# Attention and routing turns of a fused transformer block: a new order of the steps on three engines, the square root on ScalarE, and normalised rows written by two engines

## The chip, the cores and the metric

The kernel runs on one core of a Trainium2 chip. A core has TensorE (PE in the profile, with its weight loads as PEld), VectorE (DVE), ScalarE (ACT), GpSimd (POOL) and SyncE (SP), each with its own instruction queue, and they wait for each other through semaphores. The metric is the device time of one execution in microseconds, as a median of several.

## The reference

For 16 samples the block makes a sequence of 528 rows of 192 numbers (16 image patches and 512 text positions), adds a landmark attention over them, and then adds a soft mixture of 64 experts:

```
h = concat(patches(x) @ W.T + b, layernorm(sum of five embeddings and two time codes))
h = h + attention(layernorm(h))        # 12 heads of 16, 64 landmarks
h = h + experts(layernorm(h))

attention: attn1 = softmax(q @ k_landmarks.T); out = attn1 @ (pinv(attn2) @ (attn3 @ v)) @ w_proj.T + b_proj
experts:   xn = l2norm(x); logits = xn @ phin
           d = softmax(logits over rows); c = softmax(logits over experts)
           xs = d.T @ xn; ys = expert_mlp(xs); y = c @ ys
```

Layernorm followed by l2norm is here one scale and one shift for each row: the row's mean is taken off and the result is divided by the square root of 192 times its variance.

## The kernel before, in words

The program runs in blocks, one after the other: embedding and projections, landmark attention, the pseudo-inverse, then the function `attention` (about 835 to 1312 us of the profile), then the experts, then the combination. Only `attention` is touched.

`attention` is a software pipeline over the 16 samples. One turn `i` works on three samples: the *front* of sample i+1 (scores against the landmarks, softmax, transposes of the probabilities, products with the values), the *tail* of sample i (output projection, residual sum into `hw`, row statistics, normalised rows `xn`, their transposes `xnT`, router logits `lgT`) and the *router* of sample i-1 (softmax over rows and over experts, the weighted sums `xs`, the stores). Turn 0 has no router part, turns 1 to 14 are the loop, turn 15 has no front, turn 16 only the router part.

The rows of a sample are cut into five tiles: in the front, tile 0 is the 16 image rows and tiles 1 to 4 are 128 rows each; in the tail, tiles 0 to 3 are the text and tile 4 the image rows.

The steps of one turn, by engine, in the order before. Within one engine this order is fixed by the `turn` functions:

- TensorE: scores 0 and 1; `tail0(i, 0)` (projections proj0, proj1); scores 2; `tail0(i, 1)` (proj2); probs 0 (transposes of the probabilities, L1446); scores 3; `tail3` (transposes rt, rt_img, L1525); probs 1; scores 4; probs 2; `tail4` part 0; probs 3; `tail4` part 1 (xs, L1537); probs 4; `tail5` (transposes xsT and eCT, L1548 to L1551); the three outputs (L1461, L1471); `tail1` (transposes of xn, L1499); `tail2` (logits, L1512, L1517).
- VectorE: `tail2` (maximum of the logits, L1816, the first step of a turn); for each tile `front(k)` (maximum L1742 and difference L1743); `tail0(i, 0)` behind front 1 and `tail0(i, 1)` behind front 2 (sums into `hw`, L1768 and L1772); `tail3` behind front 3 (L1823 to L1827); `tail4` behind front 4 (L1832 to L1837); `statistics` (L1789 to L1795); `norms_begin` and `norms` (L1800 to L1810, with the inverse root by an integer seed of two steps and three Newton rounds of three steps each, in L148 to L156); `tail5` (L1843, L1847); `out_img` (L1755, L1758); `tail1` (xnT out of PSUM, L1782); `out` 0 and 1.
- ScalarE: the exponential of the logits (L1652); for each tile `exps(k)` (L1629) and `evac(k)` (probabilities out of PSUM, L1624); among them `tail3` (rt out of PSUM), `tail4` (exponential for the softmax over experts, L1662), `tail4_xs`, `tail5` (eCT into `CT`); `tail0` (all five tiles of `xn`, L1642); `out` (logarithm L1680 and exponential L1683 for the reciprocal of the denominators); `tail2` (logits out of PSUM).
- GpSimd, in this order in its loop: `values` (L1390), `residual` (copies `hw` into `h`, L1401 and L1402, when proj1 and proj2 have been read), `keys` (L1379 and L1380, when scores 4 are done).

All transposed probabilities pass through one PSUM slot, T, so probs k+1 waits for `evac(k)`. The products of the tail and router share the one-bank slots R0 and R1 in the order of the list `AT_TAIL`: the claim of a product waits until the product ahead of it in the same slot has been read.

Of the kernel before, what the change touches and what calls it, by code (L numbers as in the profile page):

```python
# [1277 lines left out]
AT_FRONT = [(f"scores{k}", f"S{k % 2}") if q == 0 else (f"probs{k}", "T") for k in range(TT + 1) for q in range(2)]  # L1278
AT_FRONT += [("outA", "T"), ("out_img", "I"), ("outB", "O")]

AT_ROUTER = ("rt", "rt_img", "xs", "xsT", "eCT")
AT_TAIL = [("proj0", "R0"), ("proj1", "R1"), ("proj2", "R0"), ("rt", "R1"), ("rt_img", "R0"), ("xs", "R1"), ("xsT", "R0"), ("eCT", "R1")]
AT_TAIL += [("xnT0", "R0"), ("xnT1", "R1"), ("lgT", "R0"), ("lgT_img", "R1")]
AT_DVE, AT_GP = 38, 3
TILES = TT + 1


def attention(nc, c, t, sb, sem):
# [44 lines left out]
    cleared = sem("at_cleared")  # L1333
    shifted, exp_in = sem("at_shifted"), sem("at_exp_in")
    h_in, den_in, ln_in = sem("at_h_in"), sem("at_den_in"), sem("at_ln_in")
    normed, xn_in = sem("at_normed"), sem("at_xn_in")
    names = ("d_shift", "eD_in", "c_shift", "eC_in", "eC_scaled", "d_scale")
    d_shift, eD_in, c_shift, eC_in, eC_scaled, d_scale = (sem("at_" + n) for n in names)
    dve_done, gp_done, c_stored = sem("at_dve"), sem("at_gp"), sem("at_c_stored")
# [6 lines left out]
    with nc.Block() as block:  # L1346
# [74 lines left out]
        def _(te):  # L1421
# [53 lines left out]
            def tail0(b, part):  # L1475

                for product in ("outA", "out_img", "outB"):
                    F_.wait_free(te, product, b)
                for k in ((4, 0, 1), (2, 3))[part]:
                    n, c0 = tiles[k]  # L1480
                    product = "proj0" if k == 4 else f"proj{1 + k // 2}"
                    lo = H * (k % 2) if k < 4 else 0
                    if k in (4, 0, 2):
                        R_.claim(te, product, b)
                    nc.tensor.matmul(one(product)[0:n, lo:lo + H], oA[:, c0:c0 + n], c.wprojT[:, 0, :], start=True, stop=False)
                    last = nc.tensor.matmul(one(product)[0:n, lo:lo + H], oB[:, c0:c0 + n], c.wprojT[0:M + 1, 1, :],
                                            start=False, stop=True)
                    if k in (4, 1, 3):
                        last.then_inc(R_.full(product), 1)

            def tail1(b):
                te.wait_ge(xn_in, b + 1)
                for half in range(2):
                    product = f"xnT{half}"
                    R_.claim(te, product, b)
                    for k in range(2):
                        for e in range(2):
                            at = 2 * P * e + P * k
                            last = nc.tensor.transpose(one(product)[0:K2, at:at + P], xn[:, 2 * half + k, K2 * e:K2 * e + K2], c.ident)  # L1499
                    if half:  # L1500
                        for e in range(2):
                            last = nc.tensor.transpose(corner[:, P * e:P * e + P], xn[:, TT, K2 * e:K2 * e + K2], c.ident)
                    last.then_inc(R_.full(product), 1)
# [50 lines left out]
            def skip(*products, i):  # L1554

                for product in products:
                    R_.claim(te, product, i)
                    te.sem_inc(R_.full(product), 1)
                    te.sem_inc(R_.free(product), 1)

            def turn(i, front=True, tail=True, router=True):

                if front:
                    scores(0, i + 1)
                    scores(1, i + 1)
                if tail:
                    tail0(i, 0)
                else:
                    skip("proj0", "proj1", "proj2", i=i)
                if front:  # L1570
                    scores(2, i + 1)
                if tail:
                    tail0(i, 1)
                if front:
                    probs(0, i + 1)
                    scores(3, i + 1)
                if router:
                    tail3(i - 1)
                if front:
                    probs(1, i + 1)  # L1580
                    scores(4, i + 1)
                    probs(2, i + 1)
                if router:
                    tail4(i - 1, 0)
                if front:
                    probs(3, i + 1)
                if router:
                    tail4(i - 1, 1)
                if front:
                    probs(4, i + 1)  # L1590
                if router:
                    tail5(i - 1)
                else:
                    skip(*AT_ROUTER, i=i)
                if front:
                    out(0, i + 1)
                    out(1, i + 1)
                    out_img(i + 1)
                if tail:
                    tail1(i)  # L1600
                else:
                    skip("xnT0", "xnT1", "lgT", "lgT_img", i=i)
                if tail:
                    tail2(i)
# [17 lines left out]
        def _(sc):  # L1622
# [3 lines left out]
            def exps(k, b):  # L1626
                n = chunks[k][1]
                sc.wait_ge(shifted, ONE + b * TILES + (k + 1))
                nc.scalar.activation(e1[0:n, k, :], e1[0:n, k, :], ACT.Exp).then_inc(exp_in, 1)  # L1629
# [7 lines left out]

            def tail0(b):

                sc.wait_ge(normed, b + 1)  # L1640
                for k, (n, c0) in enumerate(tiles):
                    ins = nc.scalar.activation(xn[0:n, k, :], hw[0:n, k, :], ACT.Identity, bias=shift[0:n, k:k + 1], scale=rn[0:n, k:k + 1])  # L1642
                ins.then_inc(xn_in, 1)

            def tail2(b):
                for product, c0, n in (("lgT", NI, S), ("lgT_img", 0, NI)):
# [38 lines left out]
            def turn(i, front=True, tail=True, router=True):  # L1685

                if router:
                    tail3_exp(i - 1)
                if front:
                    exps(0, i + 1)  # L1690
                    exps(1, i + 1)
                    evac(0, i + 1)
                if router:
                    tail3(i - 1)
                if front:
                    exps(2, i + 1)
                    evac(1, i + 1)
                    exps(3, i + 1)
                    evac(2, i + 1)
                if router:  # L1700
                    tail4(i - 1)
                if front:
                    exps(4, i + 1)
                    evac(3, i + 1)
                if router:
                    tail4_xs(i - 1)
                if front:
                    evac(4, i + 1)
                if router:
                    tail5(i - 1)  # L1710
                if tail:
                    if router:
                        R_.wait_full(sc, "xs", i)
                    tail0(i)
                if front:
                    out(i + 1)
                if tail:
                    tail2(i)
# [11 lines left out]
        def _(ve):  # L1730
# [64 lines left out]
                    ch(nc.vector.bn_aggr(mv[0:n, k, :], stats[0:n, k, :]))  # L1795
                ch.wait()

            def norms_begin(b):

                ch.link(nc.vector.tensor_scalar(t1[:], mv[:, :, 1], 1e-24, 1e-29, ALU.mult, ALU.add))  # L1800
                ch.link(nc.vector.scalar_tensor_tensor(v192[:], mv[:, :, 1], float(H), t1[:], ALU.mult, ALU.max))
                for j in range(2):
                    rsqrt_step(nc, ch, rn[:], t1[:], v192[:], j)

            def norms(b):

                for j in range(2, RSQRT_STEPS):
                    rsqrt_step(nc, ch, rn[:], t1[:], v192[:], j)
                ch.wait()
                nc.vector.scalar_tensor_tensor(shift[:], mv[:, :, 0], -1.0, rn[:], ALU.mult, ALU.mult).then_inc(normed, 1)  # L1810

            def tail2(b):

# [36 lines left out]
            def turn(i, front_=True, tail=True, router=True):  # L1850

                if router:
                    tail2(i - 1)
                if front_:
                    front(0, i + 1)
                    front(1, i + 1)
                if tail:
                    tail0(i, 0)
                if front_:
                    front(2, i + 1)  # L1860
                if tail:
                    tail0(i, 1)
                if front_:
                    front(3, i + 1)
                if router:
                    tail3(i - 1)
                if front_:
                    front(4, i + 1)
                if router:
                    tail4(i - 1)  # L1870
                if tail:
                    statistics(i)
                    norms_begin(i)
                    norms(i)
                if router:
                    tail5(i - 1)
                if front_:
                    out_img(i + 1)
                if tail:
                    tail1(i)  # L1880
                if front_:
                    out(0, i + 1)
                    out(1, i + 1)
# [284 lines left out]
```

## Time and profile before

| what | value |
|---|---|
| median of 3 runs | 1529.59 us (1527.49 to 1534.92) |
| the profiled execution's own time | 1528.45 us |
| its span in the profile | 1526.4 us |
| PE busy over the span | 1229.5 us (81%) |
| DVE busy over the span | 1018.1 us (67%) |
| ACT busy over the span | 733.5 us (48%) |
| POOL busy over the span | 466.0 us (31%) |

The span is the part of the execution that the trace covers; the 2.05 us beyond it lie around it. Busy shares are averages over blocks with different limits, so they do not tell what bounds a turn of `attention`; the timelines of one turn do.

### The profile page before, as it was taken

How to read it: one execution, taken by the hardware profiler on the slowest of the kernel's cores; microseconds unless marked ns; L12 is line 12 of the kernel's file. 1: busy time of each engine (PE TensorE's matmuls, PEld its weight loads, DVE VectorE, ACT ScalarE, POOL GpSimd, SP SyncE). 2: the span in 40 equal slices, each digit the busy share in tenths (PEclk: the TensorE clock that was granted, in tenths of full speed). 3: DMA queues.
4: the chain of work that ended last, by engine and by line, in shares of the span. 5: the costliest groups of instructions: out<-in, count | busy, mean ns of one | idle time of the engine just before them, and what ended most of it. 6: DMA issues, size and time to landing. Idle time of an engine off the chain costs nothing. (4 is left out here: it accounts for less than half of the span.)

```text
span 1526.4 us, 36953 instructions
## 1 busy us (share of the span) xinstructions
PE 1229.5 (81%) x13672; PEld 884.9 (58%) x13672; DVE 1018.1 (67%) x2744; ACT 733.5 (48%) x1566; POOL 466.0 (31%) x528
## 2 busy tenths in 40 slices
PE   5119889879898889799998889898899886666775
PEld 3106667656676667599998445555556554333334
DVE  4847888879897876476655578878888886111115
ACT  2125667657676665354444455555555554201100
POOL 2367776667776660022200110111111100000000
PEclk9657999999999999899998899999999999798888
DMA  5012223222222220100000400000100000599997
GB/s 107 22 42 72 71 69 91 62 61 68 72 70 74 79 61 20 41 4 24 24 24 18 158 19 18 32 21 18 32 21 25 27 19 7 206 422 424 422 422 261
DMA packets 53189, 142.22 MB, mean 93 GB/s; under 512 B 8225, under 2 KB 30150, under 8 KB 48966
## 3 DMA queue, kind: packets, MB, share of 16 engines
q1 hardware_dynamic: 34902, 112.22, 19.5%
q0 software_dynamic: 12288, 25.18, 6.6%
q10 hardware_dynamic: 5920, 3.64, 0.8%
q8 instruction: 65, 1.06, 0.3%
q14 instruction: 14, 0.11, 0.0%
HBM read 118.94 MB, written 22.07 MB: 92 GB/s over the span
## 5 line engine op out<-in xcount | busy, mean ns | idle before, releaser
L701 PE MATMUL psum<-lm_k,lm_ql 128*128 128x64 f32 (+1 forms) x384 | 124.8, 457 | 30.1 <-ACT lm_p L890 30.1
L680 PE MATMUL psum<-lm_hnT,late_room 96*128 96x288 f32 (+1 forms) x384 | 105.4, 419 | 18.4 <-ACT lm_hnT L807 18.4
L701 PEld LDWEIGHTS psum<-lm_k,lm_ql 128*128 128x128 f32 x384 | 70.1, 205 | 84.4 <-issue 84.4
L890 ACT ACTIVATE lm_p<-psum,lm_small 128x576 f32<-128x576 f32 x96 | 70.9, 739 | 74.3 <-DVE lm_small L1012 72.8
L1446 PE MATMUL psum<-const,at_e 128*128 128x128 f32 x480 | 71.2, 286 | 36.5 <-ACT at_p1T L1624 32.4
L1629 ACT ACTIVATE at_e<-at_e 128x768 f32<-128x768 f32 (+1 forms) x80 | 67.0, 837 | 67.4 <-DVE at_e L1743 67.4
L680 PEld LDWEIGHTS psum<-lm_hnT,late_room 96*128 96x128 f32 x384 | 71.4, 196 | 34.7 <-issue 20.4
L2036 DVE COPY ex_hT<-psum 128x768 f32<-128x768 f32 x16 | 15.3, 958 | 110.4 <-PE psum L2003 110.4
L1742 DVE TENSOR_REDUCE at_neg<-psum 128x12 f32<-128x768 f32 (+1 forms) x80 | 75.8, 947 | 19.0 <-PE psum L1437 12.9
L1208 PE MATMUL psum<-pi_r,pi_q 64*64 64x80 f32 (+1 forms) x2304 | 83.9, 226 | 4.4 <-DVE pi_r L1260 4.3
L1227 ACT ACTIVATE pi_q<-psum 128x480 f32<-128x480 f32 x96 | 54.8, 571 | 65.8 <-PE psum L1201 65.8
L1012 DVE TENSOR_REDUCE lm_small<-psum 128x1 f32<-128x576 f32 x96 | 72.4, 755 | 21.0 <-PE psum L701 20.0
L1446 PEld LDWEIGHTS psum<-const,at_e 128*128 128x128 f32 x480 | 54.9, 144 | 54.2 <-ACT at_p1T L1624 44.6
L2026 ACT ACTIVATE ex_hs<-psum 128x768 f32<-128x768 f32 x16 | 13.0, 811 | 151.1 <-PE psum L1992 151.1
L1208 PEld LDWEIGHTS psum<-pi_r,pi_q 64*64 64x64 f32 x2304 | 80.1, 133 | 6.2 <-DVE pi_r L1260 6.2
L1624 ACT ACTIVATE at_p1T<-psum 128x256 f32<-128x256 f32 (+3 forms) x160 | 60.0, 426 | 48.9 <-PE psum L1446 48.9
L258 POOL DMA_INDIRECT got<-in_L_txt_npi_table,idx_b x64 | 71.6, 1119 | 23.3 <-issue 23.3
L1743 DVE TENSOR_TENSOR at_e<-psum,at_neg 128x768 f32<-128x768 f32 (+1 forms) x80 | 76.4, 955 | 2.8
L1401 POOL COPY h<-at_hw 128x768 f32 (+1 forms) x16 | 13.2, 823 | 200.2 <-DVE at_hw L1772 200.2
L258 POOL DMA_INDIRECT got<-modal_seg_table,idx_b x64 | 67.7, 1058 | 19.5 <-issue 19.5
L258 POOL DMA_INDIRECT got<-in_L_txt_word_table,idx_b x64 | 66.2, 1034 | 21.1 <-issue 18.6
L258 POOL DMA_INDIRECT got<-in_L_txt_posi_table,idx_b x64 | 63.2, 987 | 22.7 <-issue 22.7
(298 smaller groups left out, 3206.3 us busy)
## 6 DMA issues: line engine op xcount, KB each, us to landing
ex_w<-in_L_ffn_w SPq DMA_DIRECT2D x32, 2304.0 KB, 18.2
q_rows<-lm_q SPq DMA_DIRECT2D x16, 528.0 KB, 3.3
at_qb<-q_rows SPq DMA_DIRECT2D x16, 528.0 KB, 3.4
attn_rows<-lm_x SPq DMA_DIRECT2D x16, 192.0 KB, 3.4
pi_x_in<-attn_rows SPq DMA_DIRECT2D x16, 192.0 KB, 2.6
out<-h SPq DMA_DIRECT2D x16, 192.0 KB, 2.5
out<-h ACTq DMA_DIRECT2D x16, 192.0 KB, 2.5
router_rows<-at_CT SPq DMA_DIRECT2D x16, 132.0 KB, 2.3
```

The source lines that it names most:

```text
L258: gp.indirect_dma_start(out=c.got[:, k, r, :], out_offset=None, in_=t[table] if table else c.pair_dram, in_offset=bass.IndirectOffsetOnAxi ...
L680: last = nc.tensor.matmul(ps[:, bank(product), 0:width], c.wT[:, e, lo:lo + P], hnT[:, e, c0:c0 + width], start=(e == 0), stop=(e == 1))
L701: last = nc.tensor.matmul(ps[:, bank(f"sim3_{p}") + c0 // 512, 0:n], ql[:, 2 * p:2 * p + 2, :], src[:, c0:c0 + n], start=True, stop=True)
L890: nc.scalar.activation(p3[:, p % 3, :], src, ACT.Exp, bias=small[:, 3, p:p + 1], accum_out=small[:, 4, p:p + 1]).then_inc(exp3, 1)
L1012: nc.vector.tensor_reduce(small[:, 3, p:p + 1], src, AX.X, ALU.max, negate=True).then_inc(max3, 1)
L1208: last = nc.tensor.matmul(bb[s][at, p, lo:EV], q[at, s, p, 0:M], r[at, s, p, lo:EV], start=True, stop=True)
L1227: nc.scalar.activation(q[:, s], a[s], ACT.Copy).then_inc(q_in[s], 1)
L1446: last = nc.tensor.transpose(out[:, P * p:P * p + P], e1[:, k, HW * p:HW * p + HW], c.ident)
L1624: return nc.scalar.activation(dst, src, ACT.Copy, scale=scale)
L1629: nc.scalar.activation(e1[0:n, k, :], e1[0:n, k, :], ACT.Exp).then_inc(exp_in, 1)
L1742: ch.link(nc.vector.tensor_reduce(neg[0:n, k % 2, :], src, AX.X, ALU.max, negate=True))
L1743: nc.vector.tensor_tensor(e1[0:n, k, :].rearrange("p (h m) -> p h m", m=M), src, neg[0:n, k % 2, :].unsqueeze(2).to_broadcast([n, NH, M]), ...
```

## The change

The steps of a turn get another order. On TensorE scores 3 follow scores 2 directly, the router's transposes stand ahead of probs 1, and the second part of the projections (proj2) stands behind scores 4; VectorE and ScalarE follow. ScalarE makes the inverse root as exp(-0.5 ln v) in `roots`, which takes the place of the seed and of two of the three Newton rounds; one round stays on VectorE. Of the five tiles of `xn`, ScalarE writes the first two and VectorE the other three in `normalise`. Two counting semaphores, `by_dve` and `by_act`, take the place of `normed` and `xn_in`, and TensorE's `tail1` waits for each half apart.

```
-AT_TAIL = [("proj0", "R0"), ("proj1", "R1"), ("proj2", "R0"), ("rt", "R1"), ("rt_img", "R0"), ("xs", "R1"), ("xsT", "R0"), ("eCT", "R1")]
+AT_TAIL = [("proj0", "R0"), ("proj1", "R1"), ("rt", "R1"), ("rt_img", "R0"), ("proj2", "R0"), ("xs", "R1"), ("xsT", "R0"), ("eCT", "R1")]
...
+    NORM_DVE, NORM_ACT = ("varied", "shifts", "rest normed"), ("logged", "rooted", "first two normed")
...
             def tail1(b):
-                te.wait_ge(xn_in, b + 1)
                 for half in range(2):
+                    if half:
+                        te.wait_ge(by_dve, norm_step(b, "rest normed"))
+                    else:
+                        te.wait_ge(by_act, norm_step(b, "first two normed"))
...
                 if front:
                     scores(2, i + 1)
-                if tail:
-                    tail0(i, 1)
-                if front:
+                    scores(3, i + 1)
                     probs(0, i + 1)
-                    scores(3, i + 1)
                 if router:
                     tail3(i - 1)
...
                 if front:
                     probs(1, i + 1)
                     scores(4, i + 1)
+                if tail:
+                    tail0(i, 1)
...
+                if front:
                     probs(2, i + 1)
...
             def tail0(b):
-                sc.wait_ge(normed, b + 1)
-                for k, (n, c0) in enumerate(tiles):
-                    ins = nc.scalar.activation(xn[0:n, k, :], hw[0:n, k, :], ACT.Identity, bias=shift[0:n, k:k + 1], scale=rn[0:n, k:k + 1])
-                ins.then_inc(xn_in, 1)
+                sc.wait_ge(by_dve, norm_step(b, "shifts"))
+                for k in range(2):
+                    ins = nc.scalar.activation(xn[:, k, :], hw[:, k, :], ACT.Identity, bias=shift[:, k:k + 1], scale=rn[:, k:k + 1])
+                ins.then_inc(by_act, 1)
+
+            def roots(b):
+
+                sc.wait_ge(by_dve, norm_step(b, "varied"))
+                nc.scalar.activation(rn[:], v192[:], ACT.Ln).then_inc(by_act, 1)
+                sc.wait_ge(by_act, norm_step(b, "logged"))
+                nc.scalar.activation(rn[:], rn[:], ACT.Exp, scale=-0.5).then_inc(by_act, 1)
...
+                if front:
+                    exps(2, i + 1)
                 if router:
                     tail3(i - 1)
                 if front:
-                    exps(2, i + 1)
                     evac(1, i + 1)
                     exps(3, i + 1)
-                    evac(2, i + 1)
                 if router:
                     tail4(i - 1)
                 if front:
+                    evac(2, i + 1)
                     exps(4, i + 1)
...
                 if tail:
+                    roots(i)
                     if router:
                         R_.wait_full(sc, "xs", i)
                     tail0(i)
...
             def norms(b):
 
                 ch.link(nc.vector.tensor_scalar(t1[:], mv[:, :, 1], 1e-24, 1e-29, ALU.mult, ALU.add))
-                ch.link(nc.vector.scalar_tensor_tensor(v192[:], mv[:, :, 1], float(H), t1[:], ALU.mult, ALU.max))
+                nc.vector.scalar_tensor_tensor(v192[:], mv[:, :, 1], float(H), t1[:], ALU.mult, ALU.max).then_inc(by_dve, 1)
+                ve.wait_ge(by_act, norm_step(b, "rooted"))
+                for j in range(2, 5):
                     rsqrt_step(nc, ch, rn[:], t1[:], v192[:], j)
                 ch.wait()
...
+            def normalise(b):
+
+                ve.wait_ge(by_dve, norm_step(b, "shifts"))
+                for k in (2, 3, 4):
+                    n = tiles[k][0]
+                    ins = nc.vector.tensor_scalar(xn[0:n, k, :], hw[0:n, k, :], rn[0:n, k:k + 1], shift[0:n, k:k + 1], ALU.mult, ALU.add)
+                ins.then_inc(by_dve, 1)
...
                     front(2, i + 1)
-                if tail:
-                    tail0(i, 1)
-                if front_:
                     front(3, i + 1)
                 if router:
                     tail3(i - 1)
                 if front_:
                     front(4, i + 1)
+                if tail:
+                    tail0(i, 1)
                 if router:
                     tail4(i - 1)
                 if tail:
                     statistics(i)
-                    norms_begin(i)
                     norms(i)
+                    if router:
+                        R_.wait_full(ve, "xs", i)
+                    normalise(i)
                 if router:
                     tail5(i - 1)
```

## Rows read from the trace of the kernel before

**Rows 1.** Two turns by window (x instructions, then clock), and the turn's first step, L1816.

```profile
1058.04:1085.92 27.88, 23.61 (x174) 15.32 (x173) 23.28 (x62) 15.93 (x34) 3.68 (x6) 1.00 0.08 25
1085.92:1113.80 27.88, 25.29 (x174) 15.61 (x173) 23.28 (x62) 15.93 (x34) 3.68 (x6) 0.94 0.08 24
...
L1816 DVE TENSOR_REDUCE at_dstat<-at_rT x16: 702/703/704, 890.7 to 1301.2; 128x1 f32<-128x528 f32 x16
```

**Rows 2.** Timeline of VectorE in that first turn: start, us, operation, [idle before <- releaser].

```profile
1065.24 0.55 DVE L1772 TENSOR_TENSOR at_hw<-psum,h 128x384 f32<-128x384 f32 x1
1066.60 0.96 DVE L1742 TENSOR_REDUCE at_neg<-psum 128x12 f32<-128x768 f32 x1 [0.81 <-PE psum L1437]
...
1068.58 0.16 DVE L1823 RECIPROCAL at_dstat<-at_dstat 64x1 f32<-64x1 f32 x1
...
1069.34 1.30 DVE L1826 TENSOR_TENSOR at_eC<-at_rt,at_negC 128x256 f32<-128x256 f32 x1
...
1071.26 0.94 DVE L1742 TENSOR_REDUCE at_neg<-psum 128x12 f32<-128x768 f32 x1
...
1076.34 0.17 DVE L1800 TENSOR_SCALAR at_t<-at_mv 128x5 f32<-128x5 f32 x1
...
1078.96 0.17 DVE L1810 SCALAR_TENSOR_TENSOR at_shift<-at_mv,at_rn 128x5 f32<-128x5 f32 x1
...
1079.98 0.36 DVE L1755 RECIPROCAL at_rden_img<-psum 128x16 f32<-128x16 f32 x2
...
1082.32 0.69 DVE L1782 COPY at_xnT<-psum 96x512 f32<-96x512 f32 x1 [1.70 <-PE psum L1499]
```

**Rows 3.** Timeline of TensorE in the same turn.

```profile
1063.17 0.59 PE L1485 MATMUL psum<-wprojT,at_oA 128*128 128x192 f32 x2
...
1069.36 0.87 PE L1446 MATMUL psum<-const,at_e 128*128 128x128 f32 x6 [0.48 <-ACT at_p1T L1624]
...
1071.29 0.87 PE L1446 MATMUL psum<-const,at_e 128*128 128x128 f32 x6
...
1074.88 0.88 PE L1446 MATMUL psum<-const,at_e 128*128 128x128 f32 x6 [1.79 <-ACT at_p1T L1624]
...
1081.64 1.07 PE L1499 MATMUL psum<-const,at_xn 128*96 128x128 f32 x8 [1.79 <-ACT at_xn L1642]
```

**Rows 4.** Timeline of ScalarE in the same turn.

```profile
1073.22 0.84 ACT L1629 ACTIVATE at_e<-at_e 128x768 f32<-128x768 f32 x1 [1.30 <-DVE at_e L1743]
1073.97 0.85 ACT L1624 ACTIVATE at_p1T<-psum 128x512 f32<-128x512 f32 x2
...
1077.02 0.59 ACT L1624 ACTIVATE at_CT<-psum 64x512 f32<-64x512 f32 x1 [0.35 <-PE psum L1551]
1079.22 2.29 ACT L1642 ACTIVATE at_xn<-at_hw,at_shift,at_rn 128x192 f32<-128x192 f32 x5 [1.61 <-DVE at_shift L1810]
```

**Rows 5.** Timeline of GpSimd in the same turn.

```profile
1065.97 0.82 POOL L1401 COPY h<-at_hw 128x768 f32 x1 [13.10 <-DVE at_hw L1772]
...
1069.08 1.27 POOL L1379 TENSOR_TENSOR at_kl<-const,landk 128x512 f32<-128x512 f32 x1 [1.77 <-PE psum L1437]
1070.53 0.73 POOL L1380 TENSOR_TENSOR at_kl<-const,landk 128x256 f32<-128x256 f32 x1 [0.17 <-POOL at_kl L1379]
```

**Rows 6.** Timeline of VectorE in turn 14, whose GpSimd queue holds no keys.

```profile
1263.77 0.16 DVE L1823 RECIPROCAL at_dstat<-at_dstat 64x1 f32<-64x1 f32 x1
...
1265.01 0.94 DVE L1742 TENSOR_REDUCE at_neg<-psum 128x12 f32<-128x768 f32 x1
```

**Rows 7.** Lines elsewhere in the kernel: ns min/median/max, first and last start.

```profile
L822 ACT ACTIVATE lm_lnv<-lm_mv,lm_eps x32: 287/297/305, 77.7 to 594.3; 128x4 f32<-128x4 f32 x32
...
L824 ACT ACTIVATE lm_rstd<-lm_lnv x32: 205/205/206, 78.1 to 594.6; 128x4 f32<-128x4 f32 x32
...
L519 DVE TENSOR_SCALAR hn_img<-h_img,mv_i,rstd_i x16: 360/361/366, 50.4 to 54.7; 16x192 f32<-16x192 f32 x16
```

**Rows 8.** ScalarE's table loads in the experts' loop, in the page's costliest lines of ScalarE.

```profile
L2026 ACT ACT_TABLE_LOAD x8 | 10.3, 1283 | 3.0 <-PEq L1346 2.8
```

More of the change, by code:

```diff
@@ L1279 @@
 AT_FRONT += [("outA", "T"), ("out_img", "I"), ("outB", "O")]
-AT_ROUTER = ("rt", "rt_img", "xs", "xsT", "eCT")
-AT_TAIL = [("proj0", "R0"), ("proj1", "R1"), ("proj2", "R0"), ("rt", "R1"), ("rt_img", "R0"), ("xs", "R1"), ("xsT", "R0"), ("eCT", "R1")]
+AT_TAIL = [("proj0", "R0"), ("proj1", "R1"), ("rt", "R1"), ("rt_img", "R0"), ("proj2", "R0"), ("xs", "R1"), ("xsT", "R0"), ("eCT", "R1")]
 AT_TAIL += [("xnT0", "R0"), ("xnT1", "R1"), ("lgT", "R0"), ("lgT_img", "R1")]
-AT_DVE, AT_GP = 38, 3
+AT_DVE, AT_GP = 29, 3
 TILES = TT + 1
@@ L1335, in attention, with norm_step @@
     h_in, den_in, ln_in = sem("at_h_in"), sem("at_den_in"), sem("at_ln_in")
-    normed, xn_in = sem("at_normed"), sem("at_xn_in")
+    by_dve, by_act = sem("at_norms_by_dve"), sem("at_norms_by_act")
+    NORM_DVE, NORM_ACT = ("varied", "shifts", "rest normed"), ("logged", "rooted", "first two normed")
+    def norm_step(b, step):
+        steps = NORM_DVE if step in NORM_DVE else NORM_ACT
+        return 3 * b + steps.index(step) + 1
     names = ("d_shift", "eD_in", "c_shift", "eC_in", "eC_scaled", "d_scale")
@@ L1568, in turn @@
                 else:
-                    skip("proj0", "proj1", "proj2", i=i)
+                    skip("proj0", "proj1", i=i)
                 if front:
                     scores(2, i + 1)
-                if tail:
-                    tail0(i, 1)
-                if front:
+                    scores(3, i + 1)
                     probs(0, i + 1)
-                    scores(3, i + 1)
                 if router:
                     tail3(i - 1)
+                else:
+                    skip("rt", "rt_img", i=i)
                 if front:
@@ L1581, in turn @@
                     scores(4, i + 1)
+                if tail:
+                    tail0(i, 1)
+                else:
+                    skip("proj2", i=i)
+                if front:
                     probs(2, i + 1)
@@ L1593, in turn @@
                 else:
-                    skip(*AT_ROUTER, i=i)
+                    skip("xs", "xsT", "eCT", i=i)
                 if front:
@@ L1796, in statistics, with norms @@
                 ch.wait()
-            def norms_begin(b):
+            def norms(b):
                 ch.link(nc.vector.tensor_scalar(t1[:], mv[:, :, 1], 1e-24, 1e-29, ALU.mult, ALU.add))
-                ch.link(nc.vector.scalar_tensor_tensor(v192[:], mv[:, :, 1], float(H), t1[:], ALU.mult, ALU.max))
[L1802 to L1807, printed above, removed]
+                nc.vector.scalar_tensor_tensor(v192[:], mv[:, :, 1], float(H), t1[:], ALU.mult, ALU.max).then_inc(by_dve, 1)
+                ve.wait_ge(by_act, norm_step(b, "rooted"))
+                for j in range(2, 5):
                     rsqrt_step(nc, ch, rn[:], t1[:], v192[:], j)
                 ch.wait()
-                nc.vector.scalar_tensor_tensor(shift[:], mv[:, :, 0], -1.0, rn[:], ALU.mult, ALU.mult).then_inc(normed, 1)
+                nc.vector.scalar_tensor_tensor(shift[:], mv[:, :, 0], -1.0, rn[:], ALU.mult, ALU.mult).then_inc(by_dve, 1)
+            def normalise(b):
[4 more added lines that the diff above has]
+                ins.then_inc(by_dve, 1)
             def tail2(b):
```

## The prediction

> **What bounds it now.** I read the windows by turn first, then the timelines of the four engines in one turn at full clock, 1058.04 to 1085.92. A loop turn takes 27.88 us and neither big engine fills it: TensorE is busy 23.61, VectorE 23.28 [rows 1]. So waits at a few places decide, and the question is which engine waits for whom. On VectorE two waits stand out: 0.81 for scores 3 and 1.70 for the first xnT [rows 2]. TensorE waits 1.79 for evacuated probabilities ahead of probs 4 and 1.79 for `xn` ahead of its transposes [rows 3]. Follow the end back: the copy of xnT at 1082.32 starts the fixed stretch of logits and d_shift, which lasts 3.61 to the next turn. It waits for TensorE, that for ScalarE's five `xn` tiles (2.29 us), and they for the shift on VectorE at 1078.96 [rows 2 to 4]. From there back VectorE runs without a gap to its wait for scores 3. So VectorE's queue from front 3 to the shift, then ScalarE's five tiles, sets the turn.
>
> One thing inside that chain is not work. The router step `tail3` takes 2.68 us, from 1068.58 to 1071.26; L1826 in it takes 1.30 and lies on the GpSimd keys, 1069.08 to 1071.26 [rows 2, 5]. In turn 14, with no keys in the queue, the same step takes 1.24 (1263.77 to 1265.01) [rows 6]. So the collision costs 1.44 us a turn, on the path.
>
> **The change, step by step,** in the times of that turn.
>
> *Scores 3 earlier.* Scores 3 can stand where proj2 stood on TensorE, at 1063.17 [rows 3], and be full before front 2 ends. Front 3 then starts at 1065.24, where the proj2 sum started, not at 1066.60 [rows 2]: 1.36 earlier, of which 0.81 is the wait and 0.55 the sum, which comes back behind front 4. `tail3` starts 1.98 after front 3 as now [rows 2], at 1067.22. It needs rt out of PSUM; the transposes of rt move up on TensorE by the whole of proj2, and `tail3` only by the 1.36, so I charge no new wait there.
>
> *The keys move.* GpSimd's queue has `residual` ahead of `keys`, and `residual` waits for proj2, now behind front 4. The diff does not name this, but the keys can no longer meet `tail3`. So `tail3` takes 1.24 and front 4 starts at 1068.46, not 1071.26: 2.80 earlier. Next turn's scores need the keys only at its start; the residual copies and keys last about 3.7 us and are done by 1074.8. The load of the next queries on SP's queue waits for scores 4, which come no later than now.
>
> *Down to the variances.* From front 4 to L1800 is 5.08 us now [rows 2]; with 0.61 for the moved sum (0.55 and a gap), L1800 starts at 1068.46 + 5.69 = 1074.15, and the variances are done at 1074.52.
>
> *TensorE and ScalarE.* TensorE's order up to probs 2 holds the same steps as before, so it gets there at the old time less the 0.48 it waited: 1068.88 [rows 3]. Probs 3 follows 1.93 later as now, at 1070.81. ScalarE's expert softmax now stands ahead of the evacuation of probs 2, but its input is ready with the end of `tail3`, 1068.5, before probs 2 even start, so it hides. The exponential of tile 4, started at 1073.22 for want of front 4 [rows 4], can start at 1070.4. So the evacuation of probs 3 no longer queues behind it: 0.87 after 1070.81 plus a handover of 0.04, then 0.85 and 0.15, and probs 4 starts at 1072.72, not 1074.88: 2.16 earlier. The copy to `CT` moves by the same, to 1074.86 to 1075.45 [rows 3, 4].
>
> *The root.* `roots` stands behind that copy, so it starts 0.9 after the variances are ready. I price Ln by L822, 0.30, and Exp by L824, 0.21 [rows 7], with 0.04 between and 0.10 to VectorE: 1076.10. Then three Newton steps at 0.20 and the shift starts at 1076.70, instead of 1078.96: 2.26 earlier. Note that the swap by itself gives nothing here: VectorE saves eight steps of 0.20 = 1.60 and waits 1.58 in their place. What waits behind it: the shift, `normalise`, `tail5`, `out_img`, the xnT copies; on ScalarE the denominators.
>
> *Normalised rows.* VectorE's three tiles have no row. The nearest is L519, with two pointers as here, 16 starts from 50.4 to 54.7 us: 0.287 each, 0.86 for three [rows 7]; the bounds are 0.60 (three times the spacing of the small steps) and 1.08 (three times 0.361). From 1076.90 they end at 1077.76. ScalarE's two tiles take two fifths of 2.29 [rows 4], 0.92, and are done at about 1077.9. The Trainium skill (VectorE: DVE Perf Modes, "The perf-mode tier table") lets such a float32 operation between SBUF operands run at two elements a cycle; by its cycle formula I estimate 0.16 us a tile, which would make the turn 0.4 us and the kernel some 6 us shorter than my sum; no row here has this shape.
>
> *What is late next.* TensorE ends its image outputs 1.79 before 1081.64, at 1079.85 [rows 3], now 2.16 earlier, 1077.69. But xnT0 uses slot R0 behind xsT, which `tail5` must read first, and `tail5` now stands behind `normalise`: 0.82 (shift to L1755 is 1.02 [rows 2], less 0.20) gives 1078.58. TensorE starts the transposes at 1078.65, and the copy follows after 0.68 as now: 1079.33, not 1082.32. **The turn is 2.99 us shorter, 24.89.** TensorE's 23.61 still fits.
>
> *The sum.* L1816 runs 16 times from 890.7 to 1301.2, 15 intervals; 13 are 27.88 (362.4), the other two together 48.1 [rows 1]. Thirteen turns give 13 x 2.99 = 38.9. Turns 0, 14 and 15 have no collision to lose; I take 2.99 - 1.44 = 1.55 for each, 4.7. Together 43.6 us, against the profiled execution's 1528.45: 1484.9, so **1485 us**; that execution is 1.1 us under the median of the runs. What follows is an experts' loop that starts when the block ends, so nothing gives the time back.
>
> *Bounds.* `normalise` between 0.60 and 1.08: -0.26 to +0.22 a turn. The root between two 0.21 operations and two of 0.30 with 0.1 more in handovers: -0.1 to +0.2. Turns 0 and 15 between 1 and 3.5 each: -1 to +4 in all. Together 1477 to 1492 for the forecast's own case.
>
> **Rivals.**
> *The collision only moves (12 in 100).* After the change the copies start about 1071.0 and the keys run from 1072.6 to 1074.8, over L1800 and L1801 at 1074.15. The second product of 0.73 us can hold the variances to about 1075.1; ScalarE is not there before 1075.4, so it hides, by 0.3. If GpSimd is later by more than that, up to the whole 1.44 returns: 13 x 1.44 = 19, 1504 at worst. For: L1826's 1.30 [rows 2]; against: the slack. The rule that speaks against this change is in the Trainium skill (SBUF — State Buffer, "Who interferes with whom"): a VectorE operation with two SBUF inputs, or in a two-port mode, and a GpSimd operation that reads SBUF exclude each other for a whole instruction, so whichever starts second waits. The trace agrees where L1826 ends 0.3 after the first key product; by the rule the three `normalise` tiles can be hit too, but GpSimd is idle from 1074.8 to about 1077.8.
>
> *The clock (11 in 100).* Eight of the thirteen turns have a mean granted clock of 0.94, as 1085.92 has: there TensorE is busy 25.29, not 23.61, and the turn is as long [rows 1], because the 1.68 us fits into the two waits of 1.79. With the waits gone it would not: 8 x 1.68 = 13, 1498. Against: the clock fell behind such waits, and the longest one left is about 1 us.
>
> *ScalarE reloads tables (4 in 100, no change or slower).* A load takes 1.283 us, and the experts' loop has one in each of 8 iterations [rows 8]. If Ln and Exp of `roots` each load one, 2.57 us stand on the path in 16 turns: 1526, no change. From 2.7 us a turn on it decides: with four loads, the denominators' logarithm and exponential too, at most 1485 + 82 = 1567, slower. Against: `out` runs Ln, then Exp, in each turn now, and no load lies there.
>
> *The change gives more (3 in 100).* With `normalise` at its lower bound and the root earlier, 1470 to 1477.
>
> **How the numbers follow.** My forecast has 70 in 100. Over 0.5% (7.6 us) is about what a measurement of this kernel can tell from no change. Forecast, moved collision, clock and gaining more all end faster: 96 in 100; I put 0.95 there, 0.03 on the same and 0.02 on slower. The range runs from 1475 to 1501: it takes in my own case but for its last edge, the clock and most of the moved collision, and leaves out the full collision, the reloads and the larger gain, some 15 in 100.
>
> **What would show it.** Right: L1816 every 24.9 us; L1826 at 0.42 us and `tail3` near 1.24; no wait ahead of front 3; probs 4 with a TensorE wait under 0.3; a VectorE wait of 1.6 us for the root, released by ScalarE, whose Ln comes directly behind the `CT` copy. Wrong: L1800, L1801 or `normalise` stretched under GpSimd rows; a clock under 1.00 in most turns; table loads between 835 and 1312 us; or a turn near 26, with TensorE waiting for evacuations as now.

## The result, and the profile after

The changed kernel takes 1484.68 us (median of 4 runs, 1482.6 to 1485.6) against 1531.97 before (4 runs, 1527.49 to 1534.92). The ratio is 0.969, 95% interval 0.966 to 0.972. The prediction was 1485, 1475 to 1501. The profiled execution took 1484.07 with a span of 1482.2, 44.2 us less span than before. Each kernel's time is the median of its runs; of the ten of e5 further down, the two longest, 1546.93 and 1548.43, over 1.5% above its fastest, are left out.

The window of one turn answers to those of [rows 1], and so does the first step of the turns, now L1841, over the whole kernel:

```profile
1063.03:1087.79 24.76, 23.70 (x174) 15.31 (x173) 21.60 (x58) 14.90 (x33) 3.64 (x6) 1.00 0.10 27
```

```profile
L1841 DVE TENSOR_REDUCE at_dstat<-at_rT x16: 702/703/704, 889.7 to 1255.6; 128x1 f32<-128x528 f32 x16
```

All 14 loop turns last 24.75 to 24.77 us (before, thirteen of 27.87 to 27.90 and the last, without keys, 26.45), at a mean granted clock of 1.00 in each; before, eight of the thirteen long ones stood at 0.94. A granted clock of 1.00 is the higher of TensorE's two levels, 2.4 GHz; the lower, 1.2 GHz, reads as 0.50. TensorE's 23.70 us of work now nearly fill the turn.

VectorE's timeline in that turn, against [rows 2]:

```profile
1070.23 0.95 DVE L1763 TENSOR_REDUCE at_neg<-psum 128x12 f32<-128x768 f32 x1
...
1072.20 0.16 DVE L1848 RECIPROCAL at_dstat<-at_dstat 64x1 f32<-64x1 f32 x1
...
1072.96 0.43 DVE L1851 TENSOR_TENSOR at_eC<-at_rt,at_negC 128x256 f32<-128x256 f32 x1
...
1073.44 0.94 DVE L1763 TENSOR_REDUCE at_neg<-psum 128x12 f32<-128x768 f32 x1
...
1076.56 0.56 DVE L1861 TENSOR_TENSOR at_eC<-at_eC,at_negC 128x256 f32<-128x256 f32 x1
...
1079.30 0.21 DVE L1821 TENSOR_SCALAR at_t<-at_mv 128x5 f32<-128x5 f32 x1
...
1080.95 0.17 DVE L152 TENSOR_TENSOR at_t<-at_rn 128x5 f32<-128x5 f32 x1 [1.24 <-ACT at_rn L1662]
...
1081.56 0.17 DVE L1827 SCALAR_TENSOR_TENSOR at_shift<-at_mv,at_rn 128x5 f32<-128x5 f32 x1
1081.83 0.94 DVE L1834 TENSOR_SCALAR at_xn<-at_hw,at_rn,at_shift 128x192 f32<-128x192 f32 x3
...
1083.47 0.36 DVE L1776 RECIPROCAL at_rden_img<-psum 128x16 f32<-128x16 f32 x2
...
1084.18 0.69 DVE L1803 COPY at_xnT<-psum 96x512 f32<-96x512 f32 x1
```

Front 3 (1070.23) starts without a wait; the router step, 1072.20 to 1073.44, takes 1.24; its L1851 is at 0.43. The new wait for the root is 1.24. TensorE, ScalarE and GpSimd in the same turn, against [rows 3 to 5]:

```profile
1077.69 0.87 PE L1451 MATMUL psum<-const,at_e 128*128 128x128 f32 x6
...
1083.50 1.08 PE L1507 MATMUL psum<-const,at_xn 128*96 128x128 f32 x8 [0.81 <-DVE late_room L1872]
```

```profile
1079.86 0.59 ACT L1636 ACTIVATE at_CT<-psum 64x512 f32<-64x512 f32 x1 [0.39 <-PE psum L1559]
1080.47 0.21 ACT L1660 ACTIVATE at_rn<-at_v 128x5 f32<-128x5 f32 x1
1080.71 0.21 ACT L1662 ACTIVATE at_rn<-at_rn 128x5 f32<-128x5 f32 x1
1081.76 0.98 ACT L1654 ACTIVATE at_xn<-at_hw,at_shift,at_rn 128x192 f32<-128x192 f32 x2 [0.84 <-DVE at_shift L1827]
```

```profile
1076.02 0.82 POOL L1406 COPY h<-at_hw 128x768 f32 x1 [17.18 <-DVE at_hw L1793]
...
1077.33 1.26 POOL L1384 TENSOR_TENSOR at_kl<-const,landk 128x512 f32<-128x512 f32 x1
1078.76 0.73 POOL L1385 TENSOR_TENSOR at_kl<-const,landk 128x256 f32<-128x256 f32 x1 [0.17 <-POOL at_kl L1384]
```

Probs 4 follows without a wait where 1.79 stood. The transposes of `xn` wait 0.81, not for `xn` but for L1872, the last copy of `tail5`. Ln comes directly behind the `CT` copy, and the keys run 4 us behind the router step.

So the forecast's walk can be read off. Counted from the first step of the turn, forecast against measured: front 3 at 7.20 and 7.20; router step 9.18 and 9.17; front 4 10.42 and 10.41; probs 4 14.68 and 14.66; `CT` copy 16.82 and 16.83; first variance step 16.11 and 16.27; Newton steps 18.06 and 17.92; transposes 20.61 and 20.47; turn 24.89 and 24.76.

### The profile page after: what moved, and what is told of

Same layout as the page of the kernel before. It is cut to its first block and busy times, and to the rows that moved or that the text cites. A ratio compares the mean times of both kernels' runs of the same rounds, so it can differ in the third digit from the quotient of the medians.

```text
span 1482.2 us, 36834 instructions
## 1 busy us (share of the span) xinstructions
PE 1210.4 (82%) x13672; PEld 877.3 (59%) x13672; DVE 996.0 (67%) x2664; ACT 716.9 (48%) x1550; POOL 464.5 (31%) x528
## 5 line engine op out<-in xcount | busy, mean ns | idle before, releaser
L2018 PE MATMUL psum<-ex_w,ex_xg 64*32 64x384 f32 x768 | 47.9, 632 | 32.9 <-DMA ex_w<-in_L_ffn_w 27.8
L258 POOL DMA_INDIRECT got<-modal_seg_table,idx_b x64 | 68.2, 1065 | 19.5 <-issue 19.5
L1201 PE MATMUL psum<-pi_ev 64*64 64x80 f32 x1920 | 69.7, 229 | 0.0
```

Source lines behind the costliest of these rows:

```text
L258: gp.indirect_dma_start(out=c.got[:, k, r, :], out_offset=None, in_=t[table] if table else c.pair_dram, in_offset=bass.IndirectOffsetOnAxi ...
L1201: last = nc.tensor.matmul(a[s][at, p, :], x[at, s, p, 0:M], x[at, s, p, :], start=True, stop=True)
```

## Experiments

My theory was that of the prediction: two waits and a collision come off VectorE's path, and most of the gain lies in the order of the steps. The rivals: the collision was hidden; the shared rows carry the gain; TensorE's clock decides. Turns are the intervals between the first steps (L1841 or its like), read in each run's trace; "undisturbed" is a turn whose mean granted clock is 1.00. Each ratio is to the kernel before, measured beside that run (medians 1531.1 to 1532.3).

| run | time, us | ratio (95%) | undisturbed turn, us | loop turns under clock 0.99 | longest of them, us |
|---|---|---|---|---|---|
| before | 1531.97 | 1 | 27.88 | 8 of 14 | 27.90 |
| changed | 1484.68 | 0.969 (0.966 to 0.972) | 24.76 | 0 | |
| e1, keys first | 1496.77 | 0.977 (0.973 to 0.980) | 25.68 | 0 | |
| e2, before, keys late | 1532.99 | 1.000 (0.998 to 1.003) | 26.45 | 9 of 14 | 34.65 |
| e3, Newton back | 1487.92 | 0.973 (0.970 to 0.975) | 25.09 | 0 | |
| e4, rows by ScalarE | 1507.47 | 0.985 (0.982 to 0.988) | 25.44 | 4 of 14 | 31.64 |
| e5, order alone | 1536.51 | 1.002 (0.999 to 1.006) | none | 14 of 14 | 32.58 |
| e6, norms alone | 1518.71 | 0.991 (0.989 to 0.994) | 26.92 | 7 of 14 | 28.91 |
| e7, tail5 early | 1474.58 | 0.963 (0.961 to 0.966) | 24.21 | 0 | |
| e8, tail5 and root early | 1471.84 | 0.962 (0.959 to 0.964) | 23.88 | 0 | |
| e9, order alone, TensorE busy | 1502.95 | 0.982 (0.978 to 0.986) | 25.92 | 0 | |
| e10, keys late, TensorE busy | 1511.67 | 0.988 (0.984 to 0.992) | 26.45 | 0 | |

**e1: the keys back on the router step**, in the changed kernel.

```
                 values(b + 1)
+                keys(b + 2)
                 residual(b)
-                keys(b + 2)
```

> The changed kernel with one edit: GpSimd makes the keys ahead of the residual copies, as soon as scores 4 are done, so that they lie on the router step tail3 again. Theory (the collision with the keys stood on the path before, and the new order took it off): tail3 goes from 1.24 us back to about 2.68 and front 4 comes 1.44 later. TensorE now leads at that place with some slack, so not all of it arrives: the exponential of tile 4 would end at about 1077.7 of the profile after, the evacuation of probs 3 starts 0.84 later, and all behind it moves by 0.84. 13 turns give 11 us: 1496 us, turns of 25.6 instead of 24.76. Rival 1 (VectorE sets the turn as before): the full 1.44 arrives, 1503. Rival 2 (the collision was hidden by other waits): 1485, no change against the changed kernel.

Turns of 25.68, 0.92 more, 1496.8 us. In VectorE's and GpSimd's timelines of this run:

```profile
1028.63 1.43 DVE L1851 TENSOR_TENSOR at_eC<-at_rt,at_negC 128x256 f32<-128x256 f32 x1
1029.99 0.77 DVE L1852 TENSOR_TENSOR at_eC<-at_rt,at_negC 16x64 f32<-16x64 f32 x1
```

```profile
1028.52 1.27 POOL L1384 TENSOR_TENSOR at_kl<-const,landk 128x512 f32<-128x512 f32 x1 [14.01 <-PE psum L1442]
1029.95 0.72 POOL L1385 TENSOR_TENSOR at_kl<-const,landk 128x256 f32<-128x256 f32 x1 [0.17 <-POOL at_kl L1384]
```

L1851 takes 1.43 under the keys, 0.43 without. In the new order 0.92 of the loss arrives, a little over the 0.84 expected; TensorE's slack takes the rest. The theory held, and both rivals are out.

**e2: the collision alone out of the kernel before.**

```
                 residual(b)
+                gp.wait_ge(normed, b + 1)
                 keys(b + 2)
```

> The kernel before with one added wait: GpSimd starts a sample's keys only when VectorE has made the shift of that turn, so that they lie on no VectorE step with two inputs in SBUF. Nothing else is changed. Theory (the collision costs 1.44 us a turn on the path): tail3 takes 1.24 in all loop turns, turns last 26.45 instead of 27.88 as turn 14 did already, and 13 of them give 18.7 us: 1513 us. Rival (in the order before, the wait for scores 3 or for the evacuation takes the place of the collision): turns stay near 27.9, 1532.

The median did not move. But neither account holds: the undisturbed turns are the theory's 26.45, and others last 28 to 34.65. Three turns of this run by window:

```profile
939.10:967.32 28.22, 25.39 (x173) 16.73 (x173) 21.85 (x62) 15.91 (x34) 3.69 (x6) 0.92 0.08 24
967.32:1001.97 34.65, 31.82 (x174) 20.37 (x173) 22.13 (x62) 15.91 (x34) 3.69 (x6) 0.75 0.06 20
1059.27:1085.71 26.44, 23.61 (x174) 15.32 (x173) 21.84 (x63) 15.79 (x34) 3.68 (x6) 1.00 0.09 26
```

VectorE and ScalarE work nearly the same; TensorE's busy time grows from 23.61 to 31.82 as the clock column falls to 0.75. If that is the whole of it, its granted clock took back what the collision had cost; e10 below tests this.

**e3: root back on VectorE,** `roots` gone and all eleven steps in `norms`.

```
-                ve.wait_ge(by_act, norm_step(b, "rooted"))
-                for j in range(2, 5):
...
+                for j in range(RSQRT_STEPS):
```

> The changed kernel with the root back on VectorE: seed and three Newton rounds, no Ln and Exp on ScalarE; order and shared rows stay. By the prediction the swap is worth nothing (1.60 us of steps against 1.58 of waiting): 0.07 a turn, 1486 us. By the profile after, L1821 to L1827 takes 2.26 where the same stretch took 2.62 before, so the swap is worth 0.36 a turn: 16 turns give 5.8 us, 1490.5. Rival (the wait for ScalarE is a loss): faster than the changed kernel, under 1482.

25.09 a turn, 0.33 more; 1487.9, 3.2 us over the changed kernel. The swap is a small gain, more than the prediction's 0.07. The turns show it; the intervals of the two ratios overlap.

**e4: all five tiles by ScalarE,** `normalise` gone.

```
-                for k in range(2):
+                for k, (n, c0) in enumerate(tiles):
```

> The changed kernel with all five tiles of the normalised rows written by ScalarE again; root and order stay. Theory (ScalarE's tiles stand on the path when there are five, and not when there are two, as tail5 is then the later): from 1081.76 of the profile after, five tiles of 2.29 us end at 1084.05 and TensorE starts its transposes at 1084.18 instead of 1083.50: 0.68 a turn, 16 turns 10.9 us, 1495.6 us. Rival (VectorE is relieved of 0.87 us and that pays for it): 1485 or less.

The undisturbed turn is 25.44, the expected 0.68 more. The time is 12 us beyond the expectation: in two places the clock falls for two turns, 27.2 and 31.6, 27.3 and 30.0 us, 14.3 us together over four undisturbed ones. The longest of them:

```profile
1039.12:1070.76 31.64, 29.90 (x175) 18.11 (x173) 21.07 (x55) 16.22 (x36) 3.65 (x6) 0.80 0.07 21
```

**e5 and e6: each half of the change alone.** e5 has the new order with the old norms (all Newton rounds, five tiles by ScalarE); e6 has the old order with `roots`, `normalise` and the two semaphores. The core of e5 against the changed kernel, and of e6 against the kernel before:

```
-                    roots(i)
...
-                    normalise(i)
```

```
-                    norms_begin(i)
                     norms(i)
...
+                    normalise(i)
...
+                    roots(i)
```

> The new order of steps alone: seed and three Newton rounds on VectorE, all five tiles of the normalised rows on ScalarE as before. Theory (the order is the larger part of the gain, since it takes the wait for scores 3 and the collision off the path): VectorE's shift starts 2.62 after the first variance step, at 1081.92 in the times of the profile after; ScalarE's five tiles end at 1084.5 and TensorE's transposes start at 1084.6 instead of 1083.50: 1.1 a turn more than the changed kernel, 16 turns 17.6, so 1502 us, 30 us less than before. Rival (the shared rows and the root carry the gain): within 15 us of the kernel before, 1517 or more.

> The old order with the new root and the shared rows. In a turn at full clock: the CT copy ends at 1077.61 of the profile before, Ln and Exp follow, the three steps start at 1078.11, the shift at 1078.72, and TensorE's transposes, which wait for tail5 behind the three VectorE tiles, start at 1080.7 instead of 1081.64: 0.94 a turn less, 15 us in 16 turns, 1517 us. In a turn whose clock falls the CT copy comes 1.33 later, the root waits for it and the transposes start 0.39 later than before. If eight of the loop turns stay slow as before, the sum is about 1530, hardly a gain. Theory: between 1517 and 1531, and order and norms together give more than the sum of both alone. Rival (the norms carry the gain): 1500 or less.

The order alone gains nothing, 1536.5. My expectation of 1502 fell, and the time lies in the rival's range. No loop turn is undisturbed; the shortest are 27.14. One of them in stretches, and TensorE at the place:

```profile
1063.48:1083.00 19.52, 19.49 (x150) 12.07 (x149) 18.50 (x52) 11.03 (x24) 3.14 (x4) 1.00 0.08 28
1083.00:1085.00 2.00, 0.14 (x12) 0.04 (x3) 0.99 (x6) 2.00 (x6) 0.53 (x2) 1.00 0.13 29
1085.00:1089.00 4.00, 3.88 (x15) 3.45 (x16) 2.52 (x5) 2.10 (x4) 0.00 (x0) 0.57 0.09 20
```

```profile
1085.12 1.59 PE L1504 MATMUL psum<-const,at_xn 128*96 128x128 f32 x8 [1.97 <-ACT at_xn L1651]
1086.50 0.64 PE L1507 MATMUL psum<-const,at_xn 128*96 128x128 f32 x2
1086.92 2.89 PE L1517 MATMUL psum<-at_xnT,phin 96*128 96x256 f32 x8
```

TensorE works at 1.00 for 19.5 us, waits 1.97 for ScalarE's five tiles, and then has a granted clock of 0.57 for 4 us, most of it at the lower level. The logits, L1517, take 2.89 where e9 below has 1.96, and they stand on the path. e6 gains 0.9%: undisturbed turns 0.96 shorter (0.94 was worked out), and seven turns under a fallen clock. The two halves alone give nothing and about 13 us; together they give 47.

**e9 and e10: TensorE kept busy in that wait.** The same kernels as e5 and e2, with idle transposes (16 in e9, 15 in e10) ahead of those of `xn`; nothing reads their results.

```
             def tail1(b):
+                for _ in range(16):
+                    nc.tensor.transpose(corner[:, 0:P], c.ident[:, 0:K2], c.ident)
```

> The order alone, as in the run before of that name, with 16 idle transposes of a constant (about 0.11 us each, results not read) on TensorE just ahead of the transposes of the normalised rows, so that its wait of 1.97 us there is filled with work. They change nothing that the other engines do. Theory (the order alone gained nothing because TensorE's clock falls to half behind that wait, and the slow stretch then stands on the path): the granted clock stays at 1.00, turns last 1.17 more than in the changed kernel, 25.9, and 16 of them give 1484.7 + 18.7 = 1503 us. Rival (something else in the order alone is slow): still 27 to 28 us a turn, 1530 to 1540, with or without a fallen clock.

> The kernel before with the keys held back until the shift, as in the run before of that name, with 15 idle transposes of a constant on TensorE just ahead of the transposes of the normalised rows, in its wait of 1.79 us there. Theory (taking the collision away gained nothing because of the clock): the clock stays at 1.00 and all loop turns last 26.45, as the undisturbed ones did: 13 x 1.43 = 18.6 us less than before, 1513 us. Rival (the collision's price comes back elsewhere): 1525 or more.

TensorE of e9, and one of its turns:

```profile
1047.53 1.95 PE L1498 MATMUL psum<-const 128*96 128x128 f32 x16
1049.55 1.07 PE L1506 MATMUL psum<-const,at_xn 128*96 128x128 f32 x8
...
1051.06 1.96 PE L1519 MATMUL psum<-at_xnT,phin 96*128 96x256 f32 x8 [0.22 <-DVE at_xnT L1801]
```

```profile
1028.00:1053.92 25.92, 25.60 (x192) 17.03 (x193) 22.13 (x63) 15.80 (x34) 3.65 (x6) 1.00 0.09 26
```

One turn of e10:

```profile
1047.48:1073.93 26.45, 25.39 (x189) 16.92 (x188) 21.86 (x62) 15.79 (x34) 3.70 (x6) 1.00 0.08 26
```

With useless work in the wait, all loop turns are at 1.00: 25.92 in e9 and 26.45 in e10, and the times are 1503.0 and 1511.7, where the theory had 1503 and 1513. Nothing was changed but that TensorE works in that wait, so the clock that fell behind it accounts for the difference, about 34 us and 21 us. It also rules out the reason that e5's rival gave: at full clock the order alone carries most of the gain. There the halves nearly add up: the order takes 27.88 - 25.92 = 1.96 off a turn, the norms 0.96 (e6's undisturbed turns), both together 3.12. That the times of the halves do not add up is the clock's doing.

**e7 and e8: what is late in the changed kernel.** e7 does `tail5` while VectorE waits for the root; e8 also puts `roots` ahead of ScalarE's `CT` copy (the lower half of the code).

```
                 nc.vector.scalar_tensor_tensor(v192[:], mv[:, :, 1], float(H), t1[:], ALU.mult, ALU.max).then_inc(by_dve, 1)
+                if between is not None:
+                    tail5(between)
                 ve.wait_ge(by_act, norm_step(b, "rooted"))
...
                     evac(4, i + 1)
+                if tail:
+                    roots(i)
                 if router:
                     tail5(i - 1)
                 if tail:
-                    roots(i)
```

> The changed kernel with one step moved: VectorE does tail5 between the variances and the wait for the root, in the 1.24 us in which it idles there. Theory (what is late in the changed kernel is tail5, which holds slot R0 for the transposes of the normalised rows): these start when ScalarE's two tiles are done, at 1082.88 instead of 1083.50, and the xnT copy at 1083.55 instead of 1084.18: 0.63 a turn, 15 turns, 9.5 us less: 1475 us. Rival (TensorE's outputs or ScalarE's tiles are as late): 1483 to 1485.

> As the kernel with tail5 early, and ScalarE makes the root ahead of the CT copy, as soon as the variances are there. Theory: the three Newton steps start when tail5 ends, at 1080.5 instead of 1080.95; the transposes are then held by TensorE's own image outputs, 1082.7, and the xnT copy starts at 1083.45: 0.1 a turn more than with tail5 early alone, 1473 us. Rival (the root's start behind the CT copy is still what sets the turn): 0.45 a turn more, 1468. Rival 2 (the CT copy, now later, holds the next step): 1475 or more.

24.21 and 23.88 a turn, 1474.6 and 1471.8 us: both beat the changed kernel, e7 by 0.55 a turn where 0.63 was expected. VectorE's wait for the root shrinks, in e7 to half a microsecond:

```profile
1026.29 0.67 DVE L1874 COPY late_room<-psum 64x96 f32 x2
1027.45 0.17 DVE L152 TENSOR_TENSOR at_t<-at_rn 128x5 f32<-128x5 f32 x1 [0.50 <-ACT at_rn L1662]
```

In e8 that wait is gone and VectorE waits for TensorE's image outputs instead:

```profile
1023.80 0.17 DVE L152 TENSOR_TENSOR at_t<-at_rn 128x5 f32<-128x5 f32 x1
...
1025.96 0.36 DVE L1777 RECIPROCAL at_rden_img<-psum 128x16 f32<-128x16 f32 x2 [0.33 <-PE psum L1476]
```

e8's gain over e7, 0.33 a turn, lies between the theory's 0.1 and the rival's 0.45. TensorE has 23.64 us of work in a turn of 23.88; what is left to gain there is work, not order.

## Why the prediction was right, by its steps

- **Front 3 earlier, collision off, front 4 at 10.4:** right to 0.02 us. e1 shows the collision's price in the new order, 0.92 a turn; e10 shows 1.43 in the old one (27.88 to 26.45), where 1.44 was forecast.
- **Variances:** 0.16 late. GpSimd's residual copies (1076.02) now lie on VectorE's L1861, 0.56 where its old line took 0.43, and on L1862, 0.39 for 0.21, and hold it up by 0.32; the moved sum costs 0.47 instead of 0.61, which takes 0.14 of that back. What is left hides behind the wait for the root. The rival of the moved collision allowed for such a hidden delay, but from the keys.
- **The root:** the wait was 1.24, not 1.58. The root came 0.14 earlier than forecast, since Ln took 0.21, not the 0.30 of [rows 7], and the handovers took less; the other 0.2 is the later variances. The swap was sized at 0.07 a turn and measures 0.33 (e3).
- **Normalised rows:** the three tiles start 0.29 apart, 0.87 in all against 0.86 (the row's 0.94 runs to the end of the last). Each tile is recorded at 0.37 (360 to 380 ns), near the row that I chose. The estimate of 0.16 from the Trainium skill (VectorE: DVE Perf Modes, "The perf-mode tier table") is not what this shape shows.
- **What is late next:** right. The 0.81 wait names `tail5`'s copy, and moving that copy pays (e7).
- **The sum:** 13 turns of 3.12 instead of 2.99 give 40.6 instead of 38.9; turn 14 gives 1.69 and turn 15 2.31; the first step of turn 1 comes 1.0 earlier. That is 45.6, and the stretch from the last first step to the end is 1.4 longer (226.6 against 225.2; why is open): 44.2. The prediction's 43.6 is near in each of its parts, and the loop turns' 1.7 too little is nearly made up by the 1.4, which it did not have. That the median itself meets 1485 is luck in part: the medians lie 47.3 apart, and the execution that I subtracted from is 3.5 under the median before. The bounds, added up as listed for 13 turns, give 1476 to 1491, not 1477 to 1492.
- **The clock:** here the reasoning was too small. I gave it 11 in 100 as a loss that might remain, at 1.68 us a turn, and did not ask what each part alone does to it. The runs show that it decides whether the parts pay at all: e2, e4 and e5 lose about 21, 12 and 34 us to it, with turns up to 8.2 us longer (34.65 for 26.45 in e2). The prediction also misread where a fall hid before. The 1.68 did not go into two waits but into one. In the turn from 974.39 to 1002.28 of the kernel before, whose mean clock is 0.94, TensorE waits the full 1.79 ahead of probs 4, the clock falls behind that wait, and what shrinks is the wait for `xn`, from 1.79 to 0.38. Two rows of TensorE and two stretches of that turn:

```profile
991.24 1.11 PE L1446 MATMUL psum<-const,at_e 128*128 128x128 f32 x6 [1.79 <-ACT at_p1T L1624]
...
998.00 1.07 PE L1499 MATMUL psum<-const,at_xn 128*96 128x128 f32 x8 [0.38 <-ACT at_xn L1642]
...
988.60:991.20 2.60, 0.84 (x4) 0.22 (x3) 2.53 (x9) 1.60 (x3) 0.00 (x0) 1.00 0.00 0
991.20:994.10 2.90, 2.86 (x18) 1.98 (x19) 2.60 (x17) 1.45 (x3) 0.00 (x0) 0.59 0.00 0
```

In the seven other fallen turns of that kernel the clock falls at the end of that wait or behind it. In e2 and e5 the wait ahead of probs 4 is down to 0.35 and 0.03; the clock falls behind the wait for `xn`, and no such wait follows in the turn that could take it in. That is how taking away work on another engine brings the slow stretch onto the path. The changed kernel stays at 1.00 with no wait over 0.81 in a loop turn; e4, which lengthens that wait to 1.50, loses it in four turns.
- **Table loads:** none; Ln and Exp stand 0.24 apart.

## What to carry to other kernels

When TensorE is nearly full in a loop, price a change to its waits twice, at full clock and at the fallen one: a fall that hides under slack in one order stands on the path in the next. Read the granted clock turn by turn, not as a mean over the block; if a partial change gives less than its undisturbed turn promises, filling the wait with useless transposes tells in one run whether the clock is the cause. When a step is moved on one engine, walk the queues of the others too: the largest single term here, the keys, moved because `residual` in front of them waits for a moved product.

## What the runs showed that was not expected

Longest wait of TensorE in an undisturbed turn (the last loop turn, which has no keys, aside), against loop turns in which its clock fell: 0.21 (e8), 0.27 (e7), 0.81 (changed, e1) and 1.16 us (e3): none; 1.50 (e4): 4 of 14; 1.79 (before 8, e2 9, e6 7 of 14); 1.97 (e5, in a turn whose clock fell behind it): all 14. e9 and e10, with the wait filled: none. In e2 a turn's fall reached 34.65 us for work that takes 26.45 at full clock. The idle time of a turn as a whole does not sort the runs in this way: e1 idles 1.95 us a turn and kept its clock, e4 1.74 and lost it. Why some turns with the same wait kept their clock is open.
